# Splitting the first-weight loads of an expert stage between SyncE and ScalarE

## The diff under test

SyncE issues the loads of the first weights of odd tiles, behind the row load of the same tile, in the same queue. It waits until the gelus and the bias addition of the tile four back are done. ScalarE issues those of even tiles, at the place where it did before; ahead of the loop it issues those of tiles 0 and 2.

```diff
+        def w1_row(eng, t):
+            return eng.value_load(tile_w1_i[0:1, bass.ds(t, 1)], min_val=0, max_val=(EXPERTS - 1) * P)
+
+        def load_w1(eng, at, j):
+            eng.dma_start(w1_tile[:, j % W1_RING], w1b[bass.ds(at, P), :]).then_inc(w1_loaded[j % W1_RING], 16)
@@ SyncE, slot of tile t
                 sp.dma_start(rows_in[:, j], routed[bass.ds(at, P), :]).then_inc(rows_loaded[j], 16)
+                if j % 2:
+                    at = w1_row(sp, t)
+                    if lo >= W1_RING:
+                        sp.wait_ge(hid_ready, t - (W1_RING - 1))
+                        sp.wait_ge(b2_added, t - (W1_RING - 1))
+                    load_w1(sp, at, j)
@@ ScalarE
             def tile_slot(t, r, lo, hi, j):
                 gelu(t, r, lo, j)
-                if hi + W1_RING - 1 < TILES:
-                    if lo >= 1:
-                        act.wait_ge(hid_ready, t)
-                        act.wait_ge(b2_added, t)
-                    load_w1(t + W1_RING - 1, (j + W1_RING - 1) % RING)
+                if j % 2 and hi + W1_RING - 1 < TILES:
+                    act.wait_ge(hid_ready, t)
+                    act.wait_ge(b2_added, t)
+                    load_w1(act, w1_row(act, t + W1_RING - 1), (j + W1_RING - 1) % RING)
 
             act.wait_ge(table_ready, 1)
-            for t in range(W1_RING - 1):
-                load_w1(t, t)
+            for t in range(0, W1_RING, 2):
+                load_w1(act, w1_row(act, t), t)
             tile_loop(act, tile_slot)
```

More of the change, by code:

```diff
@@ L882, in gelu @@
                 ins.then_inc(hid_ready, 1)
-            def load_w1(t, j):
-                at = act.value_load(tile_w1_i[0:1, bass.ds(t, 1)], min_val=0, max_val=(EXPERTS - 1) * P)
-                act.dma_start(w1_tile[:, j % W1_RING], w1b[bass.ds(at, P), :]).then_inc(w1_loaded[j % W1_RING], 16)
             def tile_slot(t, r, lo, hi, j):
                 gelu(t, r, lo, j)
-                if hi + W1_RING - 1 < TILES:
-                    if lo >= 1:
-                        act.wait_ge(hid_ready, t)
-                        act.wait_ge(b2_added, t)
-                    load_w1(t + W1_RING - 1, (j + W1_RING - 1) % RING)
+                if j % 2 and hi + W1_RING - 1 < TILES:
+                    act.wait_ge(hid_ready, t)
+                    act.wait_ge(b2_added, t)
+                    load_w1(act, w1_row(act, t + W1_RING - 1), (j + W1_RING - 1) % RING)
             act.wait_ge(table_ready, 1)
-            for t in range(W1_RING - 1):
-                load_w1(t, t)
+            for t in range(0, W1_RING, 2):
+                load_w1(act, w1_row(act, t), t)
             tile_loop(act, tile_slot)
```

## The computation

```python
def _L0_ffn_ref(x, wr, br, w1, b1, w2, b2):
    B, S, H, F, E = (4, 256, 128, 512, 8)      # x itself is 32 x 256 x 128
    scores = jnp.einsum('bsh,he->bse', x, wr) + br
    expert_id = jnp.argmax(scores, axis=-1)
    h = jnp.einsum('bsh,ehf->ebsf', x, w1) + b1[:, None, None, :]
    h = jax.nn.gelu(h, approximate=False)
    y = jnp.einsum('ebsf,efh->ebsh', h, w2) + b2[:, None, None, :]
    one_hot = jax.nn.one_hot(expert_id, E, dtype=x.dtype)
    return jnp.einsum('ebsh,bse->bsh', y, one_hot)
...
x = _layernorm(x + _L0_ffn_ref(x, ...), axis=-1)
```

## The kernel as it stood

| what | value |
|---|---|
| median of 3 runs (lowest to highest) | 517.07 us (513.98 to 522.59) |
| the profiled execution: own time, span | 517.74 us, 515.8 us |
| TensorE busy in 360 to 400 us | 34.47 of 40.00 us |
| TensorE busy in 400 to 440 us, 440 to 480 us | 39.54 of 40.00 us in each |
| ScalarE busy in 400 to 440 us | 21.73 of 40.00 us |
| DMA engines' mean busy share in 400 to 440 us | 0.75 |

### Its profile

How to read it: one execution, slowest core, us unless ns; L and a number is a source line. 1 busy time by engine, 2 the same in 40 slices (tenths; PEclk the granted TensorE clock), 3 DMA queues, 4 the chain that set the end, 5 groups by cost and what they waited for, 6 DMA issues and landing times.

```text
span 515.8 us, 22108 instructions
## 1 busy us (share of the span) xinstructions
PE 449.6 (87%) x7770; PEld 332.2 (64%) x7771; DVE 405.8 (79%) x1405; ACT 284.2 (55%) x823; POOL 356.2 (69%) x499
## 2 busy tenths in 40 slices
PE   3899999999999999999999997108898999999990
PEld 2465666566665665666666655108887999999980
DVE  5599999999999999999999996604656666666661
ACT  3466666676665766766756663004554555555550
POOL 2335578778878788788787776643767677777774
PEclk9999999999999999999999998558999999999995
DMA  7624243343343343433433421146777677878850
GB/s 212 158 63 96 70 100 92 79 101 91 87 109 85 82 105 84 104 88 91 105 84 78 100 66 41 53 125 164 201 204 205 203 217 214 218 213 217 226 156 0
DMA packets 85014, 64.27 MB, mean 125 GB/s; under 512 B 41506, under 2 KB 72548, under 8 KB 84928
## 3 DMA queue, kind: packets, MB, share of 16 engines
q1 hardware_dynamic: 68160, 28.18, 23.5%
q10 hardware_dynamic: 12288, 26.05, 18.8%
q0 software_dynamic: 4480, 8.87, 4.8%
HBM read 49.18 MB, written 14.34 MB: 123 GB/s over the span
## 4 chain that ended last, share of the span: by engine, by line
PE 59%; ACT 15%; issue 7%; DMA 7%; DVE 5%; POOL 3%; SPq 1%; POOLq 0%; ACTq 0%; DVEq 0%
PE S L480 12%; PE T L490 10%; ACT k_own L813 9%; PE T L366 8%; PE S L356 6%; PE M L380 5%; PE M L324 5%; ACT prob_t L804 3%; DMA w_tile<-w_with_b 3%; PE M L414 3%; PE M L415 3%; PE S L344 2%; PE M L411 2%; PE M L388 2%; DMA k_rows<-v_own 2%
## 5 line engine op out<-in xcount | busy, mean ns | idle before, releaser
L880 ACT ACTIVATE hidT<-S,w_tile 128x128 f32<-128x128 f32 x284 | 81.2, 368 | 81.6 <-PE S L480 79.5
L813 ACT ACTIVATE k_own<-k_pad,cf_sb 128x256 f32<-128x256 f32 x256 | 108.7, 503 | 2.7 <-POOL k_pad L914 2.7
L804 ACT ACTIVATE prob_t<-T 128x512 f32<-128x512 f32 x128 | 69.6, 595 | 50.2 <-PE T L366 50.0
L983 POOL DMA_INDIRECT out<-done_rows,token_i x71 | 73.3, 1033 | 20.1 <-issue 18.0
L480 PE MATMUL S<-rowsT,w_tile 128*128 128x128 f32 x568 | 78.4, 282 | 7.7 <-DMA w_tile<-w_with_b 5.4
L534 DVE TENSOR_REDUCE neg_max<-S 128x16 f32<-128x1024 f32 x64 | 77.6, 1212 | 2.9 <-PE S L356 2.9
L490 PE MATMUL T<-w_sb,hidT 128*128 x568 | 78.6, 281 | 0.6 <-ACT hidT L880 0.4
L540 DVE TENSOR_TENSOR below_max<-S,neg_max 128x1024 f32<-128x1024 f32 x64 | 77.7, 1215 | 0.1
L480 PEld LDWEIGHTS S<-rowsT,w_tile 128*128 128x128 f32 x568 | 70.2, 194 | 11.9 <-DVE rowsT L742 6.0
L941 POOL DMA_INDIRECT routed_rows<-row,place_i x64 | 68.9, 1077 | 11.6 <-issue 11.4
L927 POOL TENSOR_TENSOR rstd<-veps,cf_sb 128x1 f32<-128x1 f32 x64 | 36.2, 566 | 53.5 <-DVE veps L574 53.0
(11 more groups left out here) (106 smaller groups left out, 715.4 us busy)
## 6 DMA issues: line engine op xcount, KB each, us to landing
w_tile<-w_with_b ACTq DMA_DIRECT2D x71, 322.0 KB
v_own<-k_rows SPq DMA_DIRECT2D x128, 72.0 KB, 2.5
rows_in<-routed_rows SPq DMA_DIRECT2D x71, 66.0 KB, 3.1
k_rows<-v_rows SPq DMA_DIRECT2D x32, 144.0 KB, 2.0
xT<-x_turned SPq DMA_DIRECT2D x32, 128.0 KB, 3.4
x_in<-in_x SPq DMA_DIRECT2D x32, 128.0 KB, 3.7
out<-done_rows,token_i POOLq DMA_INDIRECT x71, 3.7
routed_rows<-row,place_i POOLq DMA_INDIRECT x64, 2.6
```

The source lines that it names most:

```text
L804: act.activation(prob_t[:, u % 2, 4 * half:4 * half + 4].rearrange("p n q -> p (n q)"), T[:, half], ACT.Exp, scale=SCALE).then_inc(prob_re ...
L813: ins = act.activation(k_own[:, b % 2, h, SEG:], k_pad[:, b % 2, SEG:], ACT.Identity, scale=cfs("own8")[:, h:h + 1])
L880: ins = act.activation(hidT[:, j % 2, c * P:(c + 1) * P], S[:, j % 2, c * P:(c + 1) * P], ACT.Gelu, bias=w1_tile[:, j % W1_RING, FF + c:FF ...
L983: nc.gpsimd.indirect_dma_start(out=out_rows, out_offset=bass.IndirectOffsetOnAxis(ap=token_i[:, j:j + 1], axis=0), in_=done_rows[:, j], in ...
```

## Timing with the edit

Change in run time: +0.56%.

| | kernel before | changed kernel |
|---|---|---|
| median (22 runs each) | 515.37 us | 517.96 us |
| ratio, 95% interval | | 1.0056 [1.0037, 1.0075] |
| profiled execution: own time, span | 517.74, 515.8 us | 519.04, 517.2 us |
| first product of tile 0 to that of tile 70, profile | 151.5 us | 153.4 us |
| of this, tile 0 to tile 2 | 4.35 us | 6.45 us |

What follows compares the result with a forecast made beforehand. TensorE was taken to set the pace of the expert stage, with the weights so far nearly free. The terms sum as -5 + 5 + 1 = +1 us, giving a forecast of 518 us, range 506 to 532.

Steps and rivals of the forecast that it cites:

- weights of odd tiles leaving earlier: Expert stage: an odd tile's load leaves almost 2 us earlier, removing most of 5.4 us of weight waits; -5 us.
- two loads sharing the DMA engines: Expert stage: a pair's loads leave within half a microsecond, even tile's weights land 0.7 us later; +5 us in all.
- late weights of tile 1: Start of the expert stage: tile 1's weights leave some 10 us later, after SyncE's waits; about +1 us.
- rows that leave too late: SyncE's queue: rows queue behind weights, their lead shrinks from seven tiles to two or three; no cost in the sum.
- ScalarE's relief: Expert stage: ScalarE issues 36 loads instead of 71, called little, since its issues take 0.34 us; no term in the sum.

## Review

### Why the prediction was right in its sum and wrong in its terms

The forecast was 518 us, practically no change, summed as -5 us (weights of odd tiles leaving earlier), +5 us (two loads sharing the DMA engines) and +1 us (late weights of tile 1). Measured were 517.96 us and a ratio of 1.0056 [1.0037, 1.0075], about +2.9 us. The sum held by luck, because a term that was left at zero (rows that leave too late) took the place of one that does not exist (shared transfers). The close match in microseconds is luck as well: the forecast was added to 517.07 us, the median of three runs of the kernel before, which took 515.37 us over 22.

**The main cause: rows that leave too late.** SyncE issues in order, and the change puts the wait for a free weight buffer ahead of the rows of the next two tiles. From issue to need the rows had 9.1 us before and 3.8 us after (3.2 us for even tiles), and they take 2.8 us to land in the median, the slowest 4.2 us. Nine of TensorE's transposes waited for rows instead of two, and 36 of the 71 started within 0.25 us of the landing of their rows instead of 2. With the row loads run two tiles further ahead, and nothing else changed, the ratio fell from 1.0056 to 0.9985. With tile 1's weights issued early in both, the same edit saved 4.6 us on one chip (513.83 to 509.25 us). Holding SyncE back ahead of the rows in the kernel before, with a tiny load in the place of the weights and all weights left to ScalarE, made it 1.78% slower, so no weights are needed in the rows' queue. The prediction saw this ("their lead shrinks from seven tiles to two or three") and gave it no price. (By the medians it was less: from under five tiles of some 2 us to under two.) The step that failed was to compare tiles with a landing time and not to ask what releases the issue: the row load comes over 1 us after the weights' issue, which itself waits for the bias addition.

**Weights leave "almost 2 us earlier": wrong size.** The forecast let an odd tile's weights leave after the gelus of the tile four back. They wait for its bias addition too, which ends 1.25 us after these gelus (median of the odd tiles). The weights now leave 0.22 us after it, where they left 0.84 us after it before, and their issue to need grew only from 3.9 to 4.7 us. That is still worth a lot. With the rows ahead and tile 1's weights early, the kernel took 0.9944 [0.9920, 0.9967] of the time before, 2.9 us less; with the odd loads held back until about their old time it took 1.0056. So the forecast gain of 5 us was of the right kind and measured about 3 net of the two losses (late rows, late start). Why the late odd loads end above the kernel before, and not level with it, is not settled.

**Shared transfers, +5 us: not there.** The forecast had both loads of a pair, an even tile's weights and the next odd tile's, leave within half a microsecond, so that the even tile's land 0.7 us later. In the loop SyncE's follows ScalarE's by 1.5 us in the median, since SyncE has to wait for the bias addition, and the one that ScalarE's load needs is a tile older. The even tiles' weights landed 3.7 us after their issue in the median, 3.6 before (27 and 31 loads with all landing events). They kept their lead (4.0 us), and waits for weights fell from 5.4 to 1.5 us.

**Tile 1's late weights, +1 us: probably low, not settled.** They left at 347.31 us, after SyncE's waits for the routed rows, and the start shows it. Timeline of the changed kernel, first products of tiles 0, 1 and 2:

```profile
347.31 0.34 SPq L232 DMA_DIRECT2D w_tile<-w_with_b  x1
...
348.30 1.93 PE L492 MATMUL S<-rowsT,w_tile 128*128 128x128 f32 x8
...
351.12 1.91 PE L492 MATMUL S<-rowsT,w_tile 128*128 128x128 f32 x8
...
354.75 1.48 PE L492 MATMUL S<-rowsT,w_tile 128*128 128x128 f32 x8
```

Tile 2 starts 6.45 us after tile 0, against 4.35 us before. Part of it is TensorE's clock: the granted clock in 340 to 360 us was 0.61 of full speed, against 0.71, a mix of its two levels of 1.2 and 2.4 GHz, and the products of tiles 1 and 2 took 1.91 and 1.48 us, against 1.47 and 1.06 us. With the rows ahead, issuing tile 1's weights early saved 2.0 us (511.21 to 509.25 us), twice the term; in the kernel before, issuing them late cost nothing that can be measured (1.0005 [0.9978, 1.0033]).

**ScalarE's relief: rightly put near zero.** With the two losses removed and SyncE still issuing half of the loads, but at about the old time, the kernel took 1.0056 of the time before: slower, not faster. The Trainium skill (DMA: Bandwidth & Descriptors, section Issuing engines are not separate DMA queues) says that DMAs started by different engines run on the same 16 DMA engines and interleave, so that a second issuer saves only the time to start them. The runs agree: the split as such brought nothing that shows (1.0056), while with half a microsecond more lead the ratio was 0.9944.

By the steps run here the account is -0.56% for what is left of the change without the two losses (odd weights earlier), +0.41% for the start (0.9944 to 0.9985) and +0.71% for the late rows (0.9985 to 1.0056). These are differences of ratios in one order of undoing; the terms do not add freely, since the late rows cost 0.85% when tile 1's weights were early (0.9944 to 1.0029).

### What to carry to other kernels

An engine that issues loads in order passes every wait on to the loads behind it. Before a load that has to wait for a buffer is given to an engine that ran far ahead, read from issue to need for the loads already there, and run them further ahead first: here that alone turned a loss of 0.56% into no loss, and with tile 1's load put back to ScalarE ahead of the loop into a gain of 0.56%. For the moved load, ask which wait is the last to end, not how many tiles earlier its condition lies.

### What the runs showed of the hardware that was not expected

- The rows landed on the whole no later behind 322 KB of weights in SyncE's queue than without them: by the landing events in the trace, median 2.8 us and longest 4.2 us, against 3.0 and 5.6 us before. The even tiles' rows, which come right behind weights, took 2.7 us in the median, those of odd tiles 3.6. The first of them are issued over 1 us after the weights.
- SyncE spends far more than the 0.34 us of a DMA issue on a row load, whose address it reads from a table: two row loads in a row span 1.49 us, so they are 1.15 us apart. If a weight load takes it as long, the three loads of a pair are, by an estimate from this, 3.5 of the 4.2 us that a pair of tiles takes in the median.
